# Interleaved key rows, fold and sums at other steps, and the next context issued ahead of a batch's third stacks

## The edit

The columns of `wk` are permuted so that row 4d+n of the keys is dimension d of pair n. A stack part then takes every fourth row of the keys to every fourth row of the stack; the fourth slot of each group of four rows stays zero, and the score matmul runs over 128 rows. The stacks are zero-filled at the start; queries are projected with weights copied four wide, in one 128-column matmul instead of three of 32. The fold of a unit's heads becomes eight matmuls of 32 columns, placed right behind a pair of steps' weighing matmuls. The reciprocal of the row sums moves from a unit's second step to its sixth. The projections of the next batch start one step later, as do two of the four context splits, and the next context is issued before the stacks of the third unit.

```diff
-C_AT = {(0, 6): 0, (1, 0): 1, (1, 1): 2, (1, 2): 3}
+C_AT = {(0, 6): 0, (1, 0): 1, (1, 2): 2, (1, 3): 3}
-PROJECT_FROM = TB + 3
+PROJECT_FROM = TB + 4
-SUMS_AT, FOLD_AT, CT_AT = 1, 3, 5
+SUMS_AT, FOLD_AT, CT_AT = 5, 3, 5
...
+            if u == 0:
+                sp.wait_ge(stack_zeroed, 2)
             sp.wait_ge(p_kept, projected(b, ("k", a // 2, NCOL - 1)))
             if u >= 2:
                 sp.wait_ge(s_read, PIECES * (u - 2) + NCOL * (i + 1) + TWO)
-            rows = slice((2 * (a % 2) + i) * PR, (2 * (a % 2) + i + 1) * PR)
             for n, part in enumerate((KT[0], KT[0], KT[1])):
-                sp.dma_start(stack[n * PR:(n + 1) * PR, u % 2, i, :].bitcast(F32),
-                             part[rows, :].bitcast(F32)).then_inc(stacked[u % 2][i], 16)
+                sp.dma_start(stack[n::QH, u % 2, i, :].bitcast(F32),
+                             part[2 * (a % 2) + i::QH, :].bitcast(F32)).then_inc(stacked[u % 2][i], 16)
...
         for u in range(2, NU):
+            if u % NQ == 2 and u // NQ + 1 < B:
+                load_context(u // NQ + 1)
             for i in range(2):
                 stack_keys(u, i)
-            if u % NQ == 2 and u // NQ + 1 < B:
-                load_context(u // NQ + 1)
...
         def project_queries(p):
             for k in range(KC):
-                for n in range(STACK_PARTS):
-                    last = nc.tensor.matmul(queries_to(p)[n * PR:(n + 1) * PR, :], wq[:, k, p * PR:(p + 1) * PR], xnT[:, k, :],
-                                            start=(k == 0), stop=(k == KC - 1))
+                last = nc.tensor.matmul(queries_to(p), wq_wide[:, k, p * P:(p + 1) * P], xnT[:, k, :],
+                                        start=(k == 0), stop=(k == KC - 1))
...
-            nc.tensor.matmul(score_bank[m % 2][:, 0:n], QS[u % 2][0:SR, i, :, :], stack[0:SR, u % 2, i, at:at + n],
+            nc.tensor.matmul(score_bank[m % 2][:, 0:n], QS[u % 2][:, i, :, :], stack[:, u % 2, i, at:at + n],
                              start=True, stop=True).then_inc(s_filled, 1)
...
         def fold_heads(b, a):
             pe.wait_ge(out_read, unit(b, a) + 1)
-            for h in range(QH):
-                last = nc.tensor.matmul(out_bank[a % 2][(h % 2) * LQ:(h % 2 + 1) * LQ, D + (h // 2) * HD:D + (h // 2 + 1) * HD],
-                                        raw_out[a % 2][:, h % 2, :], fold[:, h, :], start=True, stop=True)
+            for i in range(2):
+                for g in range(P // PR):
+                    h, half = 2 * i + g * PR // LQ, slice(g * PR % LQ, g * PR % LQ + PR)
+                    last = nc.tensor.matmul(out_bank[a % 2][g * PR:(g + 1) * PR, D + i * HD:D + (i + 1) * HD],
+                                            raw_out[a % 2][:, h % 2, half], fold[:, h, :], start=True, stop=True)
...
         def beside(b, a, f):
             u = unit(b, a)
-            if f == FOLD_AT and u:
-                fold_heads((u - 1) // NQ, (u - 1) % NQ)
...
         def two_steps(first, second):
...
             weigh(*first)
             weigh(*second)
+            for b, a, f in (first, second):
+                if f == FOLD_AT and unit(b, a):
+                    fold_heads((unit(b, a) - 1) // NQ, (unit(b, a) - 1) % NQ)
             turn_ahead(*second)
             beside(*second)
...
+        act.wait_ge(wq_loaded, 16)
+        for k in range(KC):
+            nc.scalar.copy(wq_wide[:, k, :].rearrange("d (m n) -> d m n", n=QH),
+                           wq[:, k, :].rearrange("d (m n) -> d m n", n=1).to_broadcast([P, D, QH])).then_inc(wq_spread, 1)
         act.wait_ge(xT_filled, 1)
...
+        nc.gpsimd.memset(stack[:, 1, :, :].bitcast(F32), 0.0).then_inc(stack_zeroed, 1)
+        pool.wait_ge(stack_zeroed, 1)
         layer_norm_root(pool, nc, std, keep.minus_half, chain, std_ready)
...
+        nc.vector.memset(stack[:, 0, :, :].bitcast(F32), 0.0).then_inc(stack_zeroed, 1)
         dve.wait_ge(x_loaded, 16)
```

More of the change, by code:

```diff
@@ L30 @@
 PR = 2 * HD
-SR = 3 * PR
 NU = B * NQ
@@ L163, in cross_attention @@
     V = [sb(late, f"V{r}", [P, ST, D]) for r in range(2)]
+    probs_at = late.at
     probs = [sb(late, f"probs{r}", [P, 2, S]) for r in range(2)]
@@ L170, in cross_attention @@
     by_query = sb(late, "by_query", [P, NPAIR, HD])
-    fold, pairmask = sb(late, "fold", [P, QH, HD]), sb(late, "pairmask", [P, 2, LQ])
+    fold, pairmask = sb(late, "fold", [P, QH, HD]), sb(late, "pairmask", [P, 2, 2, LQ])
     bk, bv, bq = sb(late, "bk", [P, KC]), sb(late, "bv", [P, 2]), sb(late, "bq", [P, NPAIR])
@@ L177, in cross_attention @@
     stats, mv, std = sb(late, "q_stats", [P, NT, 6]), sb(late, "q_mv", [P, NT, 2]), sb(late, "q_std", [P, NT])
-    wq = sb(keep.starting, "wq", [P, KC, D])
+    wq, wq_wide = sb(keep.starting, "wq", [P, KC, D]), sb(Region(probs_at, keep.late.end), "wq_wide", [P, KC, QH * D])
     xn, xnT = sb(keep.starting, "q_xn", [P, NT, D]), sb(keep.starting, "q_xnT", [P, KC, TOK])
@@ L191, in cross_attention @@
     p_filled, k_high, p_kept = sem("c_projected"), sem("k_high"), sem("c_projection_kept")
+    stack_zeroed, wq_spread = sem("stack_zeroed"), sem("wq_spread")
     stacked = [[sem(f"stacked{r}_{i}") for i in range(2)] for r in range(2)]
@@ L310, in stack_queries @@
             r, u = a % 2, unit(b, a)
-            low = slice(PR, 2 * PR)
-            q = lambda rows, i: queries[rows, 2 * a + i:2 * a + i + 1, b * LQ:(b + 1) * LQ].to_broadcast([rows.stop - rows.start, 2, LQ])
+            q = lambda i: queries[:, 2 * a + i:2 * a + i + 1, b * LQ:(b + 1) * LQ].to_broadcast([P, 2, LQ])
             if u >= 2:
@@ L322, in stack_queries @@
             for i in range(2):
-                nc.gpsimd.tensor_tensor(QS[r][0:SR, i, :, :], q(slice(0, SR), i), pairmask[0:SR, :, :], ALU.mult).then_inc(qs_high, 1)
+                nc.gpsimd.tensor_tensor(QS[r][:, i, :, :], q(i), pairmask[:, 1, :, :], ALU.mult).then_inc(qs_high, 1)
             pool.wait_ge(qs_high, 2 * u + 2)
             for i in range(2):
-                nc.gpsimd.tensor_tensor(raw_q[low, i, :, :], q(low, i), pairmask[low, :, :], ALU.mult).then_inc(raw_ready, 1)
+                nc.gpsimd.tensor_tensor(raw_q[:, i, :, :], q(i), pairmask[:, 0, :, :], ALU.mult).then_inc(raw_ready, 1)
             pool.wait_ge(raw_ready, 2 * u + 2)
             for i in range(2):
-                nc.gpsimd.tensor_tensor(QS[r][low, i, :, :], raw_q[low, i, :, :], QS[r][low, i, :, :].bitcast(F32),
+                nc.gpsimd.tensor_tensor(QS[r][:, i, :, :], raw_q[:, i, :, :], QS[r][:, i, :, :].bitcast(F32),
                                         ALU.subtract).then_inc(qs_ready, 1)
@@ L494, in tensor @@
         last.then_inc(xT_filled, 1)
-        pe.wait_ge(wq_loaded, 16)
+        pe.wait_ge(wq_spread, KC)
         pe.wait_ge(xT_kept, 1)
@@ L557, in keep_queries @@
             act.wait_ge(q_filled, 2 * (p // 2) + 2)
-            nc.scalar.activation(queries[0:SR, p, :], queries_to(p)[0:SR, :], ACT.Identity,
-                                 bias=bq[0:SR, p:p + 1], scale=float(HD) ** -0.5).then_inc(q_kept, 1)
+            nc.scalar.activation(queries[:, p, :], queries_to(p), ACT.Identity,
+                                 bias=bq[:, p:p + 1], scale=float(HD) ** -0.5).then_inc(q_kept, 1)
         def exponentials(b, a, i, half):
@@ L600, in scalar @@
         act.dma_start(bq[:, :], dram["bq"]).then_inc(q_loaded, 16)
-        act.dma_start(pairmask[:, :, :], dram["pairmask"]).then_inc(mask_loaded, 16)
+        act.dma_start(pairmask[:, :, :, :], dram["pairmask"]).then_inc(mask_loaded, 16)
+        act.wait_ge(wq_loaded, 16)
+        for k in range(KC):
+            nc.scalar.copy(wq_wide[:, k, :].rearrange("d (m n) -> d m n", n=QH),
+                           wq[:, k, :].rearrange("d (m n) -> d m n", n=1).to_broadcast([P, D, QH])).then_inc(wq_spread, 1)
         act.wait_ge(xT_filled, 1)
@@ L1658, in laid_out @@
     repeated = lambda v: np.broadcast_to(v.reshape(1, -1), (P, v.size))
-    rows = np.arange(P) % PR // HD
+    rows, part = np.arange(P) // QH // HD, np.arange(P) % QH
+    by_row = lambda v: v.reshape(*v.shape[:-1], KC, QH, PR).swapaxes(-1, -2)
     query = np.arange(P) % LQ
@@ L1666, in laid_out @@
         "wq": a["L0_xattn_wq"].reshape(D, D),
-        "wk": a["L0_xattn_wk"].reshape(D, D),
+        "wk": by_row(a["L0_xattn_wk"].reshape(D, D)).reshape(D, D),
         "wv": a["L0_xattn_wv"].reshape(D, D),
-        "bq": np.tile(a["L0_xattn_bq"].reshape(NPAIR, PR).T, (P // PR, 1)),
-        "bk": a["L0_xattn_bk"].reshape(KC, P).T,
+        "bq": np.repeat(a["L0_xattn_bq"].reshape(NPAIR, PR).T, QH, axis=0),
+        "bk": by_row(a["L0_xattn_bk"].reshape(D)).reshape(KC, P).T,
         "bv": a["L0_xattn_bv"].reshape(NPAIR, 2, HD).transpose(0, 2, 1).reshape(P, 2),
@@ L1688, in laid_out @@
         "ident": np.eye(P, dtype=f),
-        "pairmask": np.repeat((rows[:, None] == np.arange(2)[None, :]).astype(f), LQ, axis=1).reshape(P, 2, LQ),
```

(2 more changed lines are left out.)

## What the kernel has to compute

```python
x = x + cross_attention(layernorm(x), ctx_1024, bias)   # 16 heads of 16, 64 queries, 1601 keys, 32 batches
x = x + gated_attention(layernorm(x))                   # 32 query heads, 4 key heads of 64
x = x + experts(layernorm(x))                           # 8 experts of 1024, two per token

# the cross-attention, which the change touches
q = einsum('bld,dhk->blhk', inputs_q, wq) + bq          # D = 256
k = einsum('bld,dhk->blhk', inputs_kv, wk) + bk         # over 1601 context rows
v = einsum('bld,dhk->blhk', inputs_kv, wv) + bv
logits = einsum('bqhd,bkhd->bhqk', q / sqrt(16), k) + bias
out = einsum('bhqk,bkhd->bqhd', softmax(logits), v)     # then wo
```

## The kernel as it stood

| | us |
|---|---|
| median of 3 runs | 406.19 (405.64 to 408.46) |
| the profiled execution's own time | 407.98 |
| its span (slowest core, 7) | 406.2 |
| spans of the 8 cores | 398.0 to 406.2 |
| TensorE busy | 372.5 (92%) |
| VectorE busy | 265.3 (65%) |
| ScalarE busy | 225.9 (56%) |
| GpSimd busy | 75.9 (19%) |

### Its profile

One profiled execution on the slowest core, in us unless ns is written; L12 is line 12 of the kernel. 1 busy time (PEld: TensorE's weight loads), 2 busy tenths in 40 slices (PEclk: granted clock), 3 DMA queues, 4 the chain that ended last, 5 costly groups with the idle time before them and its releaser, 6 DMA issues.

```text
span 406.2 us, 8794 instructions; the slowest of 8 cores (398.0 to 406.2 us)
## 1 busy us (share of the span) xinstructions
PE 372.5 (92%) x3352; PEld 321.0 (79%) x3352; DVE 265.3 (65%) x694; ACT 225.9 (56%) x558; POOL 75.9 (19%) x128
## 2 busy tenths in 40 slices
PE   1998866999988999969999989999999999999997
PEld 0687645888667886758876877789889999999997
DVE  3637852657857578646678485656635959878971
ACT  1614754435867347744376647564644686567550
POOL 0342245022281213722024010000000000000000
PEclk9999988899999999989999999999999889899999
DMA  7979996290881906907439806420503776653000
GB/s 169 322 173 265 237 232 196 52 219 3 192 215 26 210 11 135 265 9 160 84 71 247 249 11 200 139 75 0 187 24 111 262 246 210 210 203 108 3 0 28
DMA packets 25818, 58.47 MB, mean 144 GB/s; under 512 B 4144, under 2 KB 16560, under 8 KB 25648
## 3 DMA queue, kind: packets, MB, share of 16 engines
q1 hardware_dynamic: 25072, 57.57, 51.9%
q10 hardware_dynamic: 704, 0.33, 0.3%
HBM read 37.95 MB, written 0.26 MB: 94 GB/s over the span
## 4 chain that ended last, share of the span: by engine, by line
PE 66%; DMA 13%; SPq 12%; issue 3%; DVE 3%; ACT 2%; POOL 0%; ACTq 0%; DVEq 0%
PE bank L361 14%; PE bank L1440 10%; PE bank L1401 10%; DMA stack<-KT_low 10%; SPq L264 8%; PE bank L413 7%; PE bank L898 4%; PE bank L433 4%; PE bank L963 4%; SPq L254 3%; PE bank L399 2%; DMA raw_wv<-in_wv 2%; PE bank L1423 2%; PE bank L1383 2%; PE bank L925 2%
## 5 line engine op out<-in xcount | busy, mean ns | idle before, releaser
L657 DVE CUSTOM_DVE_ANT_0 probs<-bank,bias 128x400 f32<-128x400 f32 (+2 forms) x128 | 70.9, 570 | 35.5 <-PE bank L399 35.0
L413 PE MATMUL bank<-ident,probs 128*128 128x128 f32 (+1 forms) x416 | 68.1, 286 | 9.9 <-ACT probs L567 9.9
L567 ACT ACTIVATE probs<-probs,neg_max 128x802 f32<-128x802 f32 x64 | 61.6, 964 | 22.7 <-DVE neg_max L662 22.7
L413 PEld LDWEIGHTS bank<-ident,probs 128*128 128x128 f32 (+1 forms) x416 | 48.0, 143 | 24.6 <-ACT probs L567 12.1
L399 PE MATMUL bank<-stack,QS 96*128 96x400 f32 (+1 forms) x128 | 46.0, 394 | 5.2 <-DVE top L657 4.4
L535 ACT COPY PT<-bank 128x512 f32<-128x512 f32 x64 | 33.7, 527 | 26.5 <-PE bank L413 25.8
L433 PE MATMUL bank<-PT,V 128*32 128x128 f32 (+1 forms) x832 | 37.6, 283 | 4.1 <-ACT PT L535 3.8
L535 DVE COPY PT<-bank 128x512 f32<-128x512 f32 x48 | 32.9, 686 | 7.5 <-PE bank L413 7.1
L553 ACT ACTIVATE KT_high<-bank,bk 128x400 fp32r<-128x400 f32 (+1 forms) x32 | 18.8, 595 | 32.6 <-PE bank L361 21.1
L323 POOL TENSOR_TENSOR QS<-queries,pairmask 96x128 fp32r<-96x128 f32 x32 | 14.2, 463 | 120.3 <-PE bank L399 119.6
L1481 ACT ACTIVATE h_raw<-bank,b 128x256 f32<-128x256 f32 x56 | 24.3, 503 | 22.1 <-PE bank L1401 16.2
(11 more groups left out here) (147 smaller groups left out, 871.1 us busy)
## 6 DMA issues: line engine op xcount, KB each, us to landing
raw_w<-in_w SPq DMA_DIRECT2D x16, 1024.0 KB, 6.6
stack<-KT_high SPq DMA_DIRECT2D x64, 200.2 KB, 4.2
stack<-KT_low SPq DMA_DIRECT2D x32, 200.2 KB, 4.3
bias<-in_bias SPq DMA_DIRECT2D x8, 800.5 KB, 12.3
raw_c<-in_ctxT SPq DMA_DIRECT2D x8, 401.0 KB, 5.6
raw_c<-in_ctxT SPq DMA_DIRECT2D x8, 400.0 KB, 8.6
a_wo<-in_a_wo SPq DMA_DIRECT2D x1, 2048.0 KB, 8.9
a_wq<-in_a_wq SPq DMA_DIRECT2D x1, 1536.0 KB, 9.5
```

Of the source, the lines that this page charges most:

```text
L413: last = nc.tensor.transpose(turn_bank[r][0:n, (t % 2) * D + i * P:(t % 2) * D + (i + 1) * P], probs[a % 2][:, i, t * P:t * P + n], ident[ ...
L567: nc.scalar.activation(probs[r][:, i, at:to], probs[r][:, i, at:to], ACT.Exp, bias=neg_max[r][:, i:i + 1], accum_out=total[r][:, i, half:h ...
L657: nc.vector.tensor_tensor_reduce(probs[r][:, i, at:at + n], score_bank[m % 2][:, 0:n], bias[:, 2 * a + i, at:at + n], 1.0, LOWEST, ALU.add ...
```

## A guess before measuring

The prediction took TensorE to bound the kernel in the cross-attention (30 to 236 us). Its terms summed as 406.2 - 5 - 2 - 1 + 0.5 = 398.7, say 399 us, range 392 to 405.5.

## Timing with the edit

Change in run time: -2.8%.

The changed kernel takes 396.71 us against 407.32 us in the same session, a ratio of 0.9723 with a 95% interval from 0.9649 to 0.9797: faster by 2.8%. The profiled execution took 396.42 us and its span, on core 0, is 394.6 us.

A forecast was written before the change was run, and what follows sets the result against it.

The forecast's parts named there:

- The order of issue: Cross-attention: next context issued before the third unit's stacks is gone when the fourth's are issued, pulling ScalarE's and TensorE's wait off the path.
- the 7 us taken back: TensorE idle time recovered where the next context loads: about 5 us in 110 to 126 and 164 to 180, 2 us in 56 to 70.
- the way to the other side: Third unit's stacks land late behind the context: TensorE waits some 3 us in each of three batches, about 409 us; slower 0.09.
- The later first projection: Next batch's first projection one step later, said to help pull the wait for the fourth unit's stacks off the path; no separate size.
- The interleaved rows: Stack copies in cross-attention: spread over all partitions, each stack may land sooner; no size given.
- Fold and sums: Cross-attention units: folding beside the sums and the later sums save perhaps 1 us over sixteen units.
- The start: Kernel start: two zero fills and widened query weights, mostly under the first loads, charged 0.5 us.
- Scores over 128 rows in place of 96: Score matmuls in cross-attention: they stream the same columns and cost nothing.

## Afterwards

### Why the time was right and the reason wrong

The prediction gave 399 us (392 to 405.5) and the kernel took 396.7 us. The direction and the size were right by luck, through errors that cancelled; its main reason was wrong. Rows, fold and sums without the new order and the later steps took 382.6 us, 24 us less than the kernel before; the new order and the later steps then gave 14 us of it back. (A unit, below, is four heads of a batch; its stacks are the copies of its keys that its scores read.)

The main cause of the measured gain is the interleaving of the key rows, through the copies of the stacks. With the rows alone put into the kernel before, it took 385.3 us in place of 406.7 us, 5.0% less; with everything but the rows, 411.5 us, 1.3% more. What the rows change is the time of a packet: 6,408 bytes took 504 ns from 32 neighbouring rows to 32 neighbouring rows, and 247 to 251 ns from every fourth row to every fourth row. The 96 stack copies of a core therefore leave the DMA engines sooner. With the rows alone the fourth unit's last stack lands 17.1 to 18.3 us after the last projection in place of 21.1 to 23.5 us, ScalarE's wait for these stacks before it overwrites the keys falls from 11.5 to 2.3 us in the cross-attention (slowest core of each profile), TensorE's idle time there from 17.4 to 6.1 us (mean of the cores), and its clock hardly falls any more. The Trainium skill bears on this: its page "SBUF — State Buffer", section "Door 1: The DMA port swizzle (why `[64,N]` ≈ `[32,N]`)", says that partitions 0 to 31 reach only 8 of the 16 ports through which DMA enters SBUF, and 0 to 127 all 16. The halved packet time (504 to about 250 ns) agrees with it; no run here told the reading side from the writing side.

Point by point:

- **The order of issue, priced at most of the 7 us taken back.** This step failed. The prediction read correctly that the fourth unit's stacks waited behind the context, and concluded that the context should go first. That does end the old wait: with everything but the rows, the later steps among it, ScalarE's wait for these stacks was 0.2 to 0.4 us on every core. But it costs more than it gives: with the context alone put back behind the third unit's stacks the changed kernel took 387.0 us, 9.7 us less than the whole change. The full queue now delays the third unit's stacks, which are due for scores sooner. On every core TensorE waited 1.6 to 3.8 us for them in each of three batches, and the scores started 0.1 us after they had landed. The sum had nothing for this wait; it stood only in the way to the other side.
- **The way to the other side.** The prediction named just this wait and put it at some 3 us a batch, and with 2 us at the start 409 us in all. Its sum does not come out as worded: a new wait as long as the old one, and 2 us more at the start, give 408.2 us. The wait measured 9.6 us in three batches on the slowest core, 7.1 us in the mean of the cores. What it left out was the clock: after a stop of 3.5 us TensorE ran the next 6 us at a granted clock of 0.50. With everything but the rows, where the stops were up to 7.4 us on the slowest core, this way came true, at 411.5 us.
- **The later first projection, counted as a help.** It failed too. With the steps of before put back for the projections and the two context splits, and all else changed, the kernel took 389.3 us, 7.4 us less: the next context is issued 0.03 us after the last projection, so a later projection also means a later context and later stacks. With the context behind the third unit's stacks the later steps still cost some 3 to 4 us (387.0 against 382.6 us, from two sessions).
- **The interleaved rows, "may land sooner", with no price.** This was the mis-sized term: nothing for it in the sum, 21.4 us measured alone. The trace of the kernel before shows it. Here is its DMA view from 114.5 to 121 us, in 40 slices: the tail of the context with the first stack packets (to about 115.5 us), then stacks.

```profile
DMA  9999999897999899699979999799779694030210
GB/s 374 492 414 453 493 414 177 158 237 158 237 237 197 197 276 298 158 276 237 316 197 276 276 237 276 158 197 276 158 158 316 158 276 118 0 79 0 79 39 0
```

The engines are as busy in the seventh slice as in the sixth, and the rate falls from 414 to 177 GB/s: the same busy engines moved the stacks at about half the rate of the context. The prediction saw the full queue (a DMA share of 0.85) and took it for a matter of order, not of copies that take twice their time.

- **Fold and sums, 1 us.** Right in kind, somewhat small: with the rows in, they bring 2.7 us together (385.3 to 382.6). How it divides between them was not tried. Undone in the whole change, the fold makes no difference that can be told (398.9 against 396.7, with intervals that overlap).
- **The start, 0.5 us.** It costs nothing that shows: to the first transposes the changed kernel needs 42.0 us in the mean of the cores, as before (2.0 us of it lost to a clock of 0.81 there), and with the rows alone 40.5 us. Whether those 1.5 us come from the wider query projection or from the first stacks was not tried.
- **Scores over 128 rows in place of 96.** Right as far as the rows show: the shortest score matmul took 342 ns before and 339 ns with the rows alone, and the median 399 and 354 ns.

### What to carry to other kernels

When a transfer is late, ask first whether it is slow, and only then whether it stands in the wrong place: set the rate that busy DMA engines reach on it beside the rate of another transfer in the same queue. A copy of a quarter of the rows went twice as fast here when it was laid out over all 128, at the price of another layout of the weights on the host; where a copy of few rows is late, that is worth trying. And the reordering of a full queue here only moved the wait, to a costlier place; before it is made, look at which of the two transfers is due first, and at what releases the one that is put in front.

### What the runs showed of the hardware

- A DMA packet of 6,408 bytes took half as long between rows spread over all partitions (246 to 251 ns) as between 32 neighbouring ones (480 to 505 ns), with the same packets, queue and bytes.
- Stops of TensorE cost more than their length here. After a stop of 3.5 us in the changed kernel it ran 6 us at a granted clock of 0.50, its lower level of 1.2 GHz; where TensorE's longest named wait in the cross-attention was 0.6 us on the profiled core (the rows alone), the mean clock was 1.0 on seven of eight cores and 0.996 on the eighth. Some records of 0.81 lie elsewhere, on all cores of two traces (from 318.9 us on core 7 of the kernel before, from 19.5 us on core 0 of the changed one) and in none of the other six traces; what brings them on stays open.
